# Weighting the values of both halves of a step together in a decoder layer's self attention

### Which function is being tuned?

```python
q1, q2 = (q[:, :H], q[:, H:])      # H = 16 heads, 8 wide; v is 16 wide
k1, k2 = (k[:, :H], k[:, H:])
def sdpa(qh, kh):
    scores = jnp.einsum('bhqd,bhkd->bhqk', qh, kh) * scale
    a = jax.nn.softmax(scores, axis=-1)
    return jnp.einsum('bhqk,bhkd->bhqd', a, v)
o = sdpa(q1, k1) - lam * sdpa(q2, k2)
o = o * jax.lax.rsqrt(jnp.mean(o * o, axis=-1, keepdims=True) + EPS) * subln_w * (1.0 - LAMBDA_INIT)
x = x + o.transpose(0, 2, 1, 3).reshape(Bm, Nm, C) @ W_proj + b_proj
```

### What does the change do?

Both weightings of a step are issued in the second half of the next step, after that half's products for the row maxima. VectorE's transpose and inversion of a step, and GpSimd's combination, are issued one step later in their programs. A few pieces of other work that depend on them are put half a step or a step later.

```diff
-VALUES_AT = {2: ((8, 0), (11, 0)), 3: ((16, 0), (19, 1))}
+VALUES_AT = {2: ((8, 1), (11, 0)), 3: ((16, 1), (19, 1))}
...
-CLIP_AT = {0: 8, 1: 16, 2: 25}
-SQUARE_AT = {0: (9, 0), 1: (17, 1), 2: (26, 1)}
-SUM_AT = {0: (9, 0), 1: (18, 1), 2: (27, 0)}
-ROOT_AT = {0: ((10, 0), (11, 0), (12, 0), (12, 1)), 1: ((20, 0), (20, 1), (21, 0), (21, 1)), 2: ((28, 0), (28, 0), (28, 0), (28, 0))}
+CLIP_AT = {0: 9, 1: 17, 2: 25}
+SQUARE_AT = {0: (10, 0), 1: (18, 0), 2: (26, 1)}
+SUM_AT = {0: (10, 0), 1: (18, 1), 2: (27, 0)}
+ROOT_AT = {0: ((10, 1), (11, 0), (12, 0), (12, 1)), 1: ((20, 0), (20, 1), (21, 0), (21, 1)), 2: ((28, 0), (28, 0), (28, 0), (28, 0))}
...
                 exps(s, 0)
                 if s + LEAD < STEPS:
                     scores(s + LEAD, 0)
-                if s:
-                    pv(s - 1, 1)
                 between(s, 0)
                 exps(s, 1)
                 if s + LEAD < STEPS:
                     scores(s + LEAD, 1)
-                pv(s, 0)
+                if s:
+                    pv(s - 1, 0)
+                    pv(s - 1, 1)
                 if s + LEAD - 1 < STEPS:
                     turn_max(s + LEAD - 1)
                 between(s, 1)
+            pv(STEPS - 1, 0)
             pv(STEPS - 1, 1)
...
                 if s + LEAD < STEPS:
                     max_of(s + LEAD, 0)
-                if s:
-                    turn_o(s - 1)
-                    invert(s - 1)
-                else:
+                if s >= 2:
+                    turn_o(s - 2)
+                    invert(s - 2)
+                if s == 0:
                     make_lambda()
                 between(s, 0)
                 if s + LEAD < STEPS:
                     max_of(s + LEAD, 1)
                 between(s, 1)
-            turn_o(STEPS - 1)
-            invert(STEPS - 1)
+            for s in (STEPS - 2, STEPS - 1):
+                turn_o(s)
+                invert(s)
...
                 if s + LEAD - 1 < STEPS:
                     split_max(s + LEAD - 1)
-                if s:
-                    combine(s - 1)
+                if s >= 2:
+                    combine(s - 2)
                 between(s)
+            combine(STEPS - 2)
             combine(STEPS - 1)
```

### What did one profiled run look like?

How to read it: one execution, slowest core, us unless ns; L and a number is a source line. 1 busy time by engine, 2 the same in 40 slices (tenths; PEclk the granted TensorE clock), 3 DMA queues, 4 the chain that set the end, 5 groups by cost and what they waited for, 6 DMA issues and landing times.

```text
span 542.2 us, 10970 instructions
## 1 busy us (share of the span) xinstructions
PE 526.4 (97%) x3816; PEld 370.6 (68%) x3816; DVE 310.3 (57%) x670; ACT 261.6 (48%) x427; POOL 229.1 (42%) x474
## 2 busy tenths in 40 slices
PE   8998899999999999999999999999999999999998
PEld 7554455445556567666865584488999999999557
DVE  5969788999999978982426732111222222222285
ACT  8346666746656657356213101106666666665110
POOL 2446786586555654230100046651434434433200
PEclk9999999999999999999999999999999999999999
DMA  7984463545242259900199062222332333332382
GB/s 231 254 225 150 148 209 103 168 148 170 83 149 80 85 82 192 268 0 1 61 350 349 15 206 96 88 79 63 95 99 89 89 99 91 88 97 79 130 295 79
DMA packets 62725, 72.99 MB, mean 135 GB/s; under 512 B 14832, under 2 KB 55792, under 8 KB 61136
## 3 DMA queue, kind: packets, MB, share of 16 engines
q1 hardware_dynamic: 58688, 61.11, 39.7%
q0 software_dynamic: 3792, 10.39, 5.5%
q10 hardware_dynamic: 192, 0.79, 0.6%
HBM read 45.84 MB, written 26.03 MB: 133 GB/s over the span
## 4 chain that ended last, share of the span: by engine, by line
PE 76%; DVE 9%; SPq 5%; issue 4%; DMA 2%; ACT 1%; POOL 1%; ACTq 0%; DVEq 0%; POOLq 0%
PE ps L732 20%; PE ps L802 16%; PE ps L745 10%; PE ps L813 7%; PE ps L514 3%; PE ps L642 3%; DVE nmax L1007 2%; PE ps L502 2%; SPq L1910 2%; PE ps L791 2%; PE ps L481 2%; PE ps L616 2%; DVE OT L1014 2%; PE ps L445 1%; SPq L1925 1%
## 5 line engine op out<-in xcount | busy, mean ns | idle before, releaser
L802 PE MATMUL ps<-xt,Wn 128*128 128x128 f32 x752 | 91.8, 275 | 0.3 <-ACT xt L1598 0.3
L802 PEld LDWEIGHTS ps<-xt,Wn 128*128 128x128 f32 x752 | 87.7, 192 | 0.6 <-ACT xt L1598 0.5
L1007 DVE TENSOR_REDUCE nmax<-ps 128x8 f32<-128x1024 f32 x64 | 77.5, 1214 | 15.7 <-PE ps L481 15.0
L1784 POOL DMA_INDIRECT y_rows<-yo,goes_to x47 | 46.0, 978 | 82.0 <-DVE yo L1278 81.7
L1494 ACT ACTIVATE prob<-ps 128x1024 f32<-128x1024 f32 x64 | 65.3, 1021 | 24.5 <-PE ps L502 24.4
L1270 DVE TENSOR_TENSOR ht<-sa,ps 128x256 f32<-128x256 f32 x47 | 19.8, 422 | 99.2 <-PE ps L813 95.2
L1591 ACT ACTIVATE sil<-ps 128x512 f32<-128x512 f32 x32 | 19.1, 597 | 112.2 <-PE ps L732 106.5
L732 PE MATMUL ps<-xT,W2s 128*128 128x512 f32 x128 | 60.2, 592 | 0.0
L732 PE MATMUL ps<-xT,W1s 128*128 128x512 f32 x124 | 58.5, 594 | 0.0
L745 PE MATMUL ps<-W3s,hTs 128*128 128x256 f32 x256 | 56.0, 379 | 0.0
L1889 POOL DMA_INDIRECT x_slots<-XN,slot_i x32 | 31.3, 980 | 58.2 <-DVE slot_i L1251 38.9
(11 more groups left out here) (194 smaller groups left out, 840.9 us busy)
## 6 DMA issues: line engine op xcount, KB each, us to landing
W<-in_L_ffn_routed_w_dram SPq DMA_DIRECT2D x12, 1024.0 KB
pack_q<-qk_parts SPq DMA_DIRECT2D x48, 128.0 KB, 3.1
xg<-x_slots SPq DMA_DIRECT2D x47, 129.0 KB
x_slots<-zero SPq DMA_DIRECT2D x11, 512.0 KB, 10.1
qk_parts<-part SPq DMA_DIRECT2D x21, 256.0 KB, 3.1
pack_k<-qk_parts SPq DMA_DIRECT2D x42, 128.0 KB, 3.0
yg<-y_rows SPq DMA_DIRECT2D x4, 1024.0 KB, 8.7
Cx<-in_ctx_dram SPq DMA_DIRECT2D x5, 512.0 KB, 4.0
```

The costliest lines, as they stand in the source:

```text
L802: r = t.matmul(ps[:, 2 + p, h * P:(h + 1) * P], Wn[:, n % 3, k, h * P:(h + 1) * P], xt[:, p, k, :], start=(k == 0), stop=(k == KT - 1))
L1007: v.tensor_reduce(nmax[:, s % 4, a, :, :], ps[:, b:b + 2, :].rearrange("p m (h t) -> p m h t", h=4), AX_X, ALU.max, negate=True).then_inc( ...
L1784: g.indirect_dma_start(out=y_rows, out_offset=bass.IndirectOffsetOnAxis(ap=goes_to[:, n:n + 1].bitcast(U32), axis=0), in_=yo[:, p, :], in_ ...
```

### What were the times without the change?

| | us |
|---|---|
| Time, median of three runs | 544.49 |
| Lowest and highest run | 542.64, 548.03 |
| Span of the profiled execution | 542.2 |
| TensorE busy, whole span | 526.4 (97%) |
| VectorE busy, whole span | 310.3 (57%) |
| ScalarE busy, whole span | 261.6 (48%) |
| GpSimd busy, whole span | 229.1 (42%) |

### Faster or slower?

The edit cost 0.73% of the run time.

The changed kernel took 548.93 us (median of 6 runs, 548.12 to 549.45) beside 544.35 us for the kernel before: a ratio of 1.0073, 95% interval 1.0045 to 1.0101. It is slower by 4.6 us.

What follows compares the result with a forecast made beforehand. The prediction took TensorE and VectorE as the shared limit in self attention. About 3 us gained by pairing against 3 us of transpose waits and 0.6 us at the end came near nothing: 544.5 us, 8 times in 10 between 537 and 551.

Steps and rivals of the forecast that it cites:

- 3 gained, 3 and 0.6 lost: Self attention's sum: about 3 us from paired weightings, against 3 us waiting for transposes and 0.6 us at its end.
- The pair on TensorE: In each of 31 steps, two weightings back to back may overlap fill and drain: 0.1 us each, about 3 us gained.
- The limit: In self attention TensorE (29.27 of 30 us) and VectorE (27.57) share it; TensorE's gain must fit VectorE's free tenth.
- The wait for the transpose: TensorE reaches the weightings about 0.58 us sooner, the transpose hardly earlier: 0.3 us lost in ten steps, about 3 us.
- The end: Behind self attention's last exponential one more weighting is left, 0.6 us lost; most later work moves along with it.
- The slower way: VectorE ends last in most steps: 25 steps lose 0.3 us or more, no overlap, about 552 us; slower by over 1%: 0.26.
- The faster way: Pairs overlap by 0.2 us and TensorE's named waits vanish: 8 us gained, 536 us; faster by over 1%: 0.26.

### Why was the prediction right in part and wrong in its sum?

The predicted 544.5 us was 4.4 us too low. That 548.9 us still lay between 537 and 551 owes to the width of the range, not to the sum of "3 gained, 3 and 0.6 lost".

**The main cause.** The pairing made TensorE's work shorter (the weightings were busy for 34.3 us, 40.9 before) but not VectorE's (310.2 us over the whole span, 310.3 before), so TensorE waited for VectorE; and the work that was moved along with the pairing came to worse places. Three places were found: VectorE's transpose was left behind a row maximum in every step, while TensorE now came to its next weighting sooner; the squares and sums of the first chunk's normalization (a chunk is four sequences) came half a step to a step later, into steps in which VectorE had no room (2.90 us busy of 3); and two transposes with the last pair between them lay behind the loop. With the transpose ahead of the maximum, the last step as before and the squares half a step earlier, the kernel with paired weightings took 545.3 us beside 544.2 for the kernel before (ratio 1.0016, interval 0.9993 to 1.0038), where the changed kernel took 548.9 beside 544.4 (1.0073): some 3.4 of the 4.6 us. The later sums and the late end alone, put on the kernel before with no pairing at all, made it 3.6 us slower (548.54 beside 544.92; ratio 1.0055), dips of TensorE's clock included. The pairing itself brought no gain that could be measured.

**The pair on TensorE: right, and a little better than forecast.** The prediction gave it 0.1 us a step, about 3 us in all. The pair held TensorE for 1.00 us where two singles held it for 1.14. The time was saved on TensorE and not on the kernel.

**The limit: right.** The prediction said that a gain on TensorE must fit VectorE's free time. With the three places undone no wait for the transpose was left, but the wait for the maxima was 8.2 us, 3.5 in the changed kernel and 2.5 before, and the time no better than before. Steps 0 to 6, where VectorE was busy for 29.56 of 34.38 us, became 0.9 us shorter; steps 14 to 20, where it was busy for 32.35 of 34.32, became 0.7 us longer.

**The wait for the transpose: right in kind, wrongly priced.** The prediction had 0.3 us lost in ten steps. The changed kernel shows the wait at 19 places, 7.6 us in all against 2.2. Yet with the transpose put ahead of the maximum and nothing else, this wait was 1.7 us and the time only 0.6 us less (548.32), or 1.9 us less in the one run in which TensorE's clock did not dip. The wait for the maxima had risen to 8.1 us. The step from a wait to its worth failed here, for the prediction and for the forecast of 541 to 545 us for that reorder alike.

**The end: mis-sized.** The prediction let the end of self attention grow by one weighting, 0.6 us. Behind the last exponential it grew by 2.4 us, since the first of two transposes stands behind other VectorE work and the last pair waits for it; 0.5 us comes back in a shorter last step. With the last step alone put back as before, the kernel gained 1.2 us (547.75).

**The later squares and sums: put at nothing.** The prediction did not price the constants that the change moves along. Steps 10 to 13, into which the first chunk's sums moved, took 23.27 us, 21.18 before. With the later sums and the late end on the kernel before and the weightings in halves, they took 22.61 us at full granted clock, so about 1.4 us in that run go with the moved sums and not with the pairing. With the later sums alone the kernel before became 2.1 us slower by the medians (547.01 beside 544.92), most of these runs with dips of the clock. Moving just the squares half a step earlier gained 1.4 us on the changed kernel (547.57). This missing term, the short one for the end, and the 3 us booked as a gain where only TensorE's work became shorter are the steps of the sum that failed.

**The two ways to another end.** The slower way (VectorE last in most steps, 552 us) named the right engine and too large a price: steps 21 to 30 took 57.13 us, 57.64 before. The faster way (an overlap of 0.2 us and no waits, 536 us) counted 6.2 us for the overlap and only the transpose's 2.2 of the 4.7 us of waits. It fell, since data that were there early did not start the transpose early: in an early step the pair before it ended at 66.26, the maximum ran from 68.00, and the transpose behind it from 69.15. The Trainium skill says in "DVE: scalar operands, raw-bit mode, write accounting and state across instructions", section "Flops that outlive an instruction", that the DVE's queue is one in-order queue. The trace of that step agrees.

**What stays open.** At full granted clock the kernel with the three places undone took 545.2 us (median of 9 runs), the kernel before 543.9 (9 runs), and in 72 of the 81 pairs of these runs it is the slower one. So some 1.3 us probably remain, in steps 10 to 20 by the traces; whether the pairing or the moved places of the value projections hold them was not tested. Why the clock dips more often in some of these kernels is open too: in one profiled run the only dip lay at 35 to 42 us, ahead of everything that was changed.

### What carries over to other kernels?

When work is batched on the busiest engine, look at the engine that it hands to: list in program order what that engine has ahead of the piece that must come back, for data that are ready early gain nothing while the piece ahead of theirs in the queue still waits. Price every constant that the change must move along, by the window into which it moves and the free time there; here the moves alone, with no batching, made the kernel 3.6 us slower, dips of the clock included. And don't book the wait that a trace names as the gain of removing it: another wait on the same engine may stand right behind it.

### What did the runs show of the hardware?

TensorE's granted clock fell to the lower of its two levels in the middle of busy stages. In the run with the transpose first it was 1.00 from 95 to 98 us with TensorE busy for 1.46 of 3 us, 0.50 from 99 to 102 us, and 1.00 again from 103 us; the longest named wait in those first 3 us was 1.30 us. In the stretch at 0.50 a pair of weightings took 1.93 us, not 1.07. Such a dip adds to what the waits before it cost, but it does not follow each time: the changed kernel was busy for 1.56 of 3 us from 97 to 100 us, and its granted clock stayed at 1.00. The Trainium skill says in "TensorE: Matmul & The Clock Gate", section "Part 1: The HAM clock gate", that the default is the throttled state at 1.2 GHz and that activity releases it to 2.4 GHz. The rows agree in the two levels, 0.50 and 1.00.

Two groups of weightings back to back, each of four heads with 32 columns of the array, took 1.00 us, where a single group took 0.57 us, both by the start of the next work.
